# A two-layer attention and expert kernel: the down bias moved into the first expert loop, fewer merge instructions, the choice of experts in two groups, and constant matmuls in TensorE's pauses

## The chip, the cores and the metric

The kernel runs on one core of one Trainium2 chip. The metric is the device time of one execution in microseconds. The time of a kernel is the median of its runs; the profile is of one further execution, which has a span (first to last instruction) and a time of its own, a little longer than the span.

## The reference

There are 2048 tokens of width 256, in 16 batches of 128. Four blocks follow one another, each added to x:

```python
x = x + tanh(g_xattn[0]) * L0_xattn(layernorm(x), k, fside, ctx, ctx, 8)   # long filters by FFT, then mixing of 8 heads
x = x + tanh(g_ffn[0])   * L0_ffn(layernorm(x), ...)    # 32 experts, best 4 per token
x = x + tanh(g_xattn[1]) * L1_xattn(layernorm(x), ctx, mask)   # masked attention to the context of the batch
x = x + tanh(g_ffn[1])   * L1_ffn(layernorm(x), ...)    # 32 experts, up to 8 per token
```

The first expert block takes the 4 highest logits (with a router bias), weighs them by a softmax, and each expert gives `h @ w_down + b_down`. So a token's output holds the sum over its four experts of weight times `b_down`. The second expert block has no biases; it takes the 8 highest probabilities and keeps the first of them whose normalised running sum reaches 0.8.

## The kernel before

**Stages.** Convolution and mixing (stage A) for 16 tiles of 128 tokens; `prepare(0)`, the first router; `experts(0)`, the first expert loop; the merge with attention; `prepare(1)`; `experts(1)`; the end. PSUM is eight banks of 128 x 512 fp32 (`bank[0]` to `bank[7]`).

**First router (`prepare(0)`).** TensorE transposes the normalised tiles in pairs and multiplies them with the router (`all_transposes`, `logits`, L937 to L970); ScalarE copies the even pairs to SBUF, VectorE the odd ones (L1348 to L1352). VectorE then does the small `parameters()` (L1207), adds the router bias, takes the eight highest of each of 16 tiles (L1375), replaces the chosen ones by a mark (L1397) and makes the mask (L1400). TensorE issues `keep_warm(7)`, seven matmuls of a constant matrix of ones (L972, helper at L885), before it waits for the mask and sums it over tokens (L973). The rest lays out a table of work: which expert has how many tiles of tokens. Rows of x, of weights and of places go to a table in DRAM. `ranks()` on GpSimd gives each chosen pair of token and expert a place in `y_table`, which has four rows a token.

**First expert loop (`experts(0)`).** 40 steps here, each handles a pair of tiles of 128 gathered rows. `by_tiles` (L285) emits eight steps straight and then a hardware loop whose body has two steps, then some to empty the pipeline. The steps of all engines are skewed:

- TensorE (L1078), step v: `find_rows(v - 1)`, `x_turn(v - 3)`, `gate_up(v - 4)`, `h_turn(v - 5)`, `down(v - 6)`.
- VectorE (L1561): `mark(v)`, `index(v - 1)`, `first_half(v - 4)`, `weigh(v - 6)`, `second_half(v - 4)`. `weigh` (L1557) multiplies the down result by each row's weight, out of bank 6 or 7, and raises `s["y"]`.
- ScalarE (L806): `x_turned(v - 3)`, `sigmoid(v - 4)`, `h_turned(v - 5)`, `keep_weights(v - 2)`; the last one also writes `sel`, a matrix that picks expert e's bias (L781).
- GpSimd (L602): `gather(v - 1)` and `add_rows(v - 6)`, two indirect DMAs each.

`down` waits for `s["y"]` at v - 1 before it writes bank 6 + p, where p alternates:

```python
def down(v, p, e):
    pe.wait_ge(s["htc"], v + 1)
    wait(pe, s["y"], v - 1)
```

**The merge.** The down bias isn't in the loop. After it TensorE transposes the weights `cw` (L1114), ScalarE copies them (L824), and `bias(q, p)` (L1119) multiplies them with `down_b` for each pair q of batches. SP loads the four rows of each token from `y_table` (L365), with half of the context (`memory`, L369) behind the first and the fifth pair. GpSimd adds the four rows of a pair in three instructions (L629, `sum_rows`), and copies `home_rows` (L646) before the first. Each engine then walks over the eight pairs with `pairs(w, ...)`, which emits each function with a lag in w. The functions of one pair, in order: sums (GpSimd), `add_rows` (VectorE, L1591: bank 1, then the sum), `scales(1)` (GpSimd, L632), `normalise` (ScalarE), `turn_x`, `scores` (TensorE), `mask_scores` (VectorE), `exponent` (ScalarE), `turn_attn` (TensorE, L1149), a copy (ScalarE), `readout` (TensorE, L1157), `add_readout` (VectorE), `scales(2)`, `normalise`, `turn_route` and `route` (TensorE, L1175: the logits of the second router, all in bank 0).

**Second router (`prepare(1)`).** VectorE waits for all eight pairs' logits, then takes exponent (with ScalarE), sum, maxima of 16 tiles, the running sum of eight values, the replacements and the mask. All with one instruction over 16 tiles, except the maxima and replacements.

## Time and profile before

| what | value |
|---|---|
| median of 3 runs | 775.7 us (775.14 to 776.54) |
| profiled execution, its time | 774.35 us |
| profiled execution, its span | 772.6 us |
| mean granted TensorE clock | 0.921 of full speed |
| busy: TensorE matmul, VectorE, ScalarE, GpSimd | 79%, 65%, 31%, 66% of the span |

In the rows, PE is TensorE's matmuls and PEld its weight loads (they overlap), DVE is VectorE, ACT ScalarE, POOL GpSimd, SP the queue of DMAs. Times are microseconds from the first instruction; L12 is a line of the kernel. "out<-in" are names of buffers without numbers; several buffers share memory, so `toep`, `skipv`, `fold` or `scratch` appear far from where they are first used. Behind each instruction stands in brackets how long its engine had been idle and what ended that.

### The profile page before, as it was taken

What the parts mean: (1) busy time and instruction counts of PE and PEld (TensorE: products, weight loads), DVE (VectorE), ACT (ScalarE), POOL (GpSimd) and SP (SyncE); (2) the same over time, 40 slices, a digit from 0 to 9 for tenths busy, and PEclk for the clock granted to TensorE, in tenths of its full rate; (3) what the DMA queues carried; (4) which work ended last, traced back from release to release, by engine and by line L of the source; (5) the groups of instructions that cost most, each with busy time, mean ns of one, the idle gap of its engine ahead of it and who ended that gap; (6) DMA issues with size and microseconds to landing.
All of it is one profiled execution on the core that took longest, in us unless ns stands there. A gap on an engine that the chain in (4) does not pass through costs nothing.

```text
span 772.6 us, 13938 instructions
## 1 busy us (share of the span) xinstructions
PE 608.2 (79%) x3096; PEld 465.4 (60%) x3097; DVE 506.0 (65%) x1523; ACT 241.1 (31%) x785; POOL 506.9 (66%) x497
## 2 busy tenths in 40 slices
PE   4989999676877788787774776677999999999920
PEld 1444554643766666666652555534799888888820
DVE  5999998596777877878851566266556555555212
ACT  4441120140533334334321454302343333333200
POOL 5889996043677777777764986102468888888750
PEclk9999999898999999999986599568999999999985
DMA  8990003553232322222327933741244444444448
GB/s 280 398 382 0 1 10 154 152 147 79 76 103 76 96 74 82 82 83 90 96 84 297 401 138 126 243 112 38 63 76 77 79 81 80 72 78 74 74 45 326
DMA packets 49522, 96.98 MB, mean 126 GB/s; under 512 B 16964, under 2 KB 38085, under 8 KB 47184
## 3 DMA queue, kind: packets, MB, share of 16 engines
q1 hardware_dynamic: 30256, 62.35, 23.2%
q0 software_dynamic: 19200, 34.21, 20.1%
q8 instruction: 14, 0.23, 0.1%
q14 instruction: 20, 0.16, 0.1%
q10 hardware_dynamic: 32, 0.02, 0.0%
HBM read 71.65 MB, written 32.01 MB: 134 GB/s over the span
## 4 chain that ended last, share of the span: by engine, by line
DVE 25%; PE 19%; issue 19%; POOL 14%; DMA 13%; DVEq 5%; ACT 3%; SPq 1%; POOLq 0%; ACTq 0%
DMA acc<-X,idx_y 5%; PE bank L1043 4%; DVE scratch L1557 3%; DVEq L302 2%; POOL X L582 2%; DMA X<-table,idx_x 2%; POOL fold L514 2%; PE bank L1069 2%; POOL acc L598 2%; DVE xn L1508 2%; DVE found L1511 2%; POOL X L507 2%; PE bank L1052 2%; DVE vT L1535 1%; DMA wts<-y_table 1%
## 5 line engine op out<-in xcount | busy, mean ns | idle before, releaser
L598 POOL DMA_INDIRECT acc<-X,idx_y x60 | 95.5, 1592 | 25.1 <-issue 13.1
L582 POOL DMA_INDIRECT scratch<-table,idx_x x80 | 83.7, 1046 | 32.4 <-issue 22.1
L595 POOL DMA_INDIRECT y_table<-scratch,idx_y x80 | 80.6, 1008 | 28.0 <-issue 16.5
L902 PE MATMUL bank<-scratch,toep 128*128 128x512 f32 x192 | 88.7, 608 | 5.2 <-POOL scratch L498 2.5
L1043 PE MATMUL bank<-wts,scratch 128*128 x480 | 85.0, 330 | 2.2 <-issue 1.6
L1052 PE MATMUL bank<-wts,scratch 128*128 x320 | 81.9, 384 | 0.0
L582 POOL DMA_INDIRECT X<-table,idx_x x60 | 62.8, 1046 | 28.7 <-issue 14.9
L1043 PEld LDWEIGHTS bank<-wts,scratch 128*128 128x128 f32 x480 | 77.3, 190 | 7.0 <-issue 6.9
L902 PEld LDWEIGHTS bank<-scratch,toep 128*128 128x128 f32 x192 | 34.9, 193 | 48.3 <-issue 34.0
L1052 PEld LDWEIGHTS bank<-wts,scratch 128*128 128x128 f32 x320 | 55.9, 193 | 5.6
L1069 PE MATMUL bank<-wts,scratch 96*128 x240 | 56.7, 379 | 0.2 <-issue 0.2
L1018 PE MATMUL bank<-big,toep 128*128 x160 | 27.9, 297 | 28.3 <-DVE scratch L1516 18.3
L788 ACT ACTIVATE vT<-fold 128x256 f32<-128x256 f32 x40 | 16.7, 416 | 106.2 <-DVE fold L1525 106.2
L1557 DVE TENSOR_SCALAR X<-bank,X 128x256 f32<-128x256 f32 x60 | 26.3, 480 | 34.1 <-PE bank L1069 34.1
L1018 PEld LDWEIGHTS bank<-big,toep 128*128 128x128 f32 x160 | 21.2, 189 | 43.1 <-issue 43.0
L1069 PEld LDWEIGHTS bank<-wts,scratch 96*128 96x128 f32 x240 | 43.2, 190 | 5.2 <-issue 0.4
L776 ACT ACTIVATE X<-X (+1 forms) x120 | 24.6, 205 | 68.8 <-DMA X<-table,idx_x 67.1
L1497 DVE TENSOR_SCALAR toep<-iota_f,base,starts 16x128 f32<-16x128 f32 x80 | 26.5, 391 | 27.3 <-issue 27.3
L1074 PE MATMUL bank<-wts,mixed 128*128 x160 | 42.3, 389 | 0.0
L1298 DVE TENSOR_TENSOR prod<-bank,cols 128x512 f32<-128x512 f32 x64 | 40.9, 679 | 0.3 <-PE bank L902 0.3
L1013 PEld LDWEIGHTS bank<-big,scratch 128*128 128x128 f32 x240 | 32.1, 196 | 11.0 <-issue 9.8
L1013 PE MATMUL bank<-big,scratch 128*128 x240 | 33.2, 282 | 6.4 <-DVE scratch L1492 5.2
(258 smaller groups left out, 1353.5 us busy)
## 6 DMA issues: line engine op xcount, KB each, us to landing
wts<-in_experts SPq DMA_DIRECT2D x4, 3072.0 KB, 20.5
wts<-in_experts SPq DMA_DIRECT2D x4, 2560.0 KB, 9.4
wts<-y_table SPq DMA_DIRECT2D x8, 1024.0 KB, 13.0
table<-big SPq DMA_DIRECT2D x8, 512.0 KB, 3.1
cols<-in_ctx_cols SPq DMA_DIRECT2D x4, 512.0 KB, 8.4
big<-in_ctx_rows SPq DMA_DIRECT2D x4, 512.0 KB, 9.3
wts<-rev SPq DMA_DIRECT2D x4, 512.0 KB, 10.2
acc<-no_row SPq DMA_DIRECT2D x1, 2048.0 KB
```

Source lines behind the costliest of these rows:

```text
L582: g.indirect_dma_start(out=xt[:, p, t, :], out_offset=None, in_=table[m], in_offset=bass.IndirectOffsetOnAxis(ap=idx_x[:, p, t:t + 1], axi ...
L595: g.indirect_dma_start(out=y_table, out_offset=to, in_=y[:, p, t, :], in_offset=None, bounds_check=end, oob_is_err=False).then_inc(s[f"sc{ ...
L598: g.indirect_dma_start(out=acc[t], out_offset=to, in_=y[:, p, t, :], in_offset=None, bounds_check=end, oob_is_err=False, compute_op=ALU.add)\
L902: mm = t_.matmul(bank[n][:, :], toep[:, p, (lh - k) * P:(lh - k + 1) * P], kv[:, p, k, half * 512:(half + 1) * 512], start=(k == 0), stop= ...
L1013: mm = t_.matmul(bank[1][:, t * WT:(t + 1) * WT], marks_2[:, p, t, u, :], big[:, ds(e[n] * WT, WT)], start=(u == 0), stop=(u == 1))
L1018: mm = t_.matmul(bank[1][:, t * WT:(t + 1) * WT], marks[:, p, t, :], big[:, ds(e[t] * WT, WT)], start=True, stop=True)
L1043: mm = t_.matmul(bank[2 + p][:, t * 2 * P:t * 2 * P + 2 * I], xT_2[:, p, t * KB + k, u, :], wts[:, ds(e[n] * width + k * 2 * I, 2 * I)], s ...
L1052: mm = t_.matmul(dst, xT[:, p, (t * KB + k) * P:(t * KB + k + 1) * P], wts[:, ds(e[t] * width + k * 2 * I, 2 * I)], start=False, stop=(k = ...
L1069: mm = t_.matmul(bank[6 + p][:, t * D:(t + 1) * D], hT_2[0:I, p, t, u, :], wts[0:I, ds(e[n] * width + 4 * I, D)], start=(u == 0), stop=(u ...
L1074: mm = t_.matmul(bank[6 + p][:, t * D:(t + 1) * D], hT[0:I, p, t, :], wts[0:I, ds(e[t] * width + 4 * I, D)], start=True, stop=True)
L1298: v.tensor_tensor(prod[:, lh, half * 512:(half + 1) * 512].rearrange("p (n j) -> p n j", j=G), bank[n][:, :].rearrange("p (n j) -> p n j", ...
L1557: last = v.tensor_scalar(y[:, p, t, :], bank[6 + p][:, t * D:(t + 1) * D], wt_rows[:, ds(2 * v_ + t, 1)], None, ALU.mult)
```

## The change

1. *Down bias in the loop.* `down_b` becomes fp32r and holds a value's rounded part in its first 32 rows and the rest in the next 32; ScalarE rounds, VectorE subtracts, both at the end of `prepare(0)`. TensorE gets `down_bias`, first in each step, and `down` adds onto it. ScalarE's `sel` is written one step later (`select`). The transposes of `cw`, their copies and `bias` go.
2. *Merge.* One GpSimd instruction adds two rows to two; VectorE adds both results. The first scale stands ahead of the second pair's sum, the home copy after it. The first half of the context is loaded at the start of the expert loop.
3. *Choice in two groups.* First router: tiles 0 to 7, then 8 to 15. Second router: tiles 0 to 11 while the last two pairs are still being worked on, then 12 to 15, whose logits are in bank 1.
4. *Constant matmuls.* Six when the first sum is there, two in each turn w from 2 to 7.

```diff
@@ SP
+                    for n in range(2):
+                        sp.dma_start(down_raw[n * NE:(n + 1) * NE, :], down_bias0).then_inc(s_par2, 16)
                     moved = x_moved.rearrange("(t i b) d -> b i t d", t=NT, i=G)
...
                 sp.wait_ge(N[m]["tab"], 2)
+                if m == 0:
+                    sp.wait_ge(s_bias, 5)
+                    sp.dma_start(memory[0], ctx_batch[0:NB // 2, :, :].rearrange("b s d -> s b d")).then_inc(s_mem[0], 16)
...
-                        if q % 4 == 0:
...
+                        if q == NQ // 2:
+                            sp.dma_start(memory[1], ctx_batch[NB // 2:NB, :, :].rearrange("b s d -> s b d"))\
+                                .then_inc(s_mem[1], 16)
@@ GpSimd
+            def sum_rows(q, p):
+                two = y_rows[:, 2 * q:2 * q + 2, :, :]
+                pool.wait_ge(s_sums[q], 16)
+                g.tensor_tensor(two[:, :, 0:2, :], two[:, :, 0:2, :], two[:, :, 2:4, :], ALU.add).then_inc(C["hm"], 1)
...
-            pool.wait_ge(s_sums[0], 16)
-            g.tensor_copy(home_rows, home_f[:, :].unsqueeze(2).to_broadcast([P, NT, NE])).then_inc(C["hm"], 1)
             for w in range(-1, NQ + 2):
-                pairs(w, (sum_rows(2), -1), (sum_rows(1), -1), (scales(1), 0), (scales(2), 2), (sum_rows(0), -1))
+                if w == 0:
+                    scales(1)(0, 0)
+                    sum_rows(1, 1)
+                    g.tensor_copy(home_rows, home_f[:, :].unsqueeze(2).to_broadcast([P, NT, NE])).then_inc(C["home"], 1)
+                    continue
+                pairs(w, (sum_rows, -1), (scales(1), 0), (scales(2), 2))
@@ ScalarE
+                if m == 0:
+                    act.wait_ge(s_par2, 16 * 8)
+                    a.activation(down_b[0:2 * NE, :], down_raw, ACT.Copy).then_inc(s_bias, 1)
...
+                def select(v, p):
+
+                    e = experts_of(ACTIVATION, v)
+                    wait(act, s["db"], v - 1)
+                    for t in range(2):
+                        last = a.activation(sel[:, p, t, :], eye2[:, ds(e[t], 1)].to_broadcast([P, P]), ACT.Copy)
+                    last.then_inc(s["sel"], 1)
...
                     if due(v, over, 2):
                         keep_weights(v - 2, p)
+                    if m == 0 and due(v, over, 3):
+                        select(v - 3, 1 - p)
...
             for w in range(NQ + 3):
+                if w == NQ + 2:
+                    act.wait_ge(N[1]["e0"], 1)
+                    a.activation(lg[:, 0:NT - 4, :], lg[:, 0:NT - 4, :], ACT.Exp).then_inc(N[1]["e1"], 1)
@@ TensorE
                 if m == 0:
-                    pe.wait_ge(s_bias, 3)
+                    pe.wait_ge(s_bias, 5)
...
                 def down(v, p, e):
                     pe.wait_ge(s["htc"], v + 1)
-                    wait(pe, s["y"], v - 1)
                     if m == 1:
+                        wait(pe, s["y"], v - 1)
...
-                                       wts[0:I, ds(e[t] * width + 4 * I, D)], start=True, stop=True)
+                                       wts[0:I, ds(e[t] * width + 4 * I, D)], start=False, stop=(t == 1))
                     mm.then_inc(s["dn"], 1)
+
+                def down_bias(v, p):
+
+                    wait(pe, s["y"], v - 1)
+                    t_.matmul(bank[6 + p][:, :], sel[:, p, 0, :], down_pair[:, :, :], start=True, stop=False)
+                    mm = t_.matmul(bank[6 + p][:, D:2 * D], sel[:, p, 1, :], down_b[:, :], start=False, stop=False)
+                    mm.then_inc(s["db"], 1)
...
+                    if m == 0 and due(v, over, 5):
+                        down_bias(v - 5, 1 - p)
                     if due(v, over, 1):
                         find_rows(v - 1, 1 - p, of(1))
...
-            for w in range(-1, NQ + 3):
-                pairs(w, (turn_attn, 2), (turn_route, 3), (readout, 2), (turn_x, 1), (route, 3), (scores, 1), (bias, -1))
+            pe.wait_ge(C["hm"], 1)
+            keep_warm(6, 1)
+            for w in range(NQ + 3):
+                if 2 <= w < NQ:
+                    keep_warm(2, 1)
+                pairs(w, (turn_attn, 2), (turn_route, 3), (readout, 2), (turn_x, 1), (route, 3), (scores, 1))
@@ VectorE
+                if m == 0:
+                    first, second = slice(0, NT // 2), slice(NT // 2, NT)
+                    turned(1)
+                    validity()
+                    turned(3)
+                    parameters()
+                    turned(5)
+                    v.memset(routed[:, :, NE:], NONE[m])
+                    biased(0)
+                    turned(7)
+                    link(v.memset(top[:, first, K:8], NONE[m]))
+                    take(first)
+                    biased(1)
+                    link(v.memset(top[:, second, K:8], NONE[m]))
+                    take(second)
                 else:
...
+                    v.memset(routed[:, :, NE:], NONE[m])
+                    for of in (slice(0, NT - 4), slice(NT - 4, NT)):
+                        probabilities(of)
+                        highest(of)
+                        keep_to_threshold(of)
+                        take(of)
...
             prepare(0)
+            dve.wait_ge(s_bias, 4)
+            v.tensor_tensor(down_b[NE:2 * NE, :], down_raw[NE:2 * NE, :], down_b[NE:2 * NE, :].bitcast(fp32),
+                            ALU.subtract).then_inc(s_bias, 1)
             experts(0)
...
-                link(v.tensor_tensor(two, two, bank[1][:, :], ALU.add))
-                dve.wait_ge(C["hm"], 3 * q + 4)
+                dve.wait_ge(C["hm"], q + 1)
                 by_two = two.rearrange("p (j d) -> p j d", j=2)
-                v.tensor_tensor(by_two, by_two, y_rows[:, 2 * q:2 * q + 2, 0, :], ALU.add).then_inc(C["add"], 1)
+                link(v.tensor_tensor(by_two, by_two, y_rows[:, 2 * q:2 * q + 2, 0, :], ALU.add))
+                v.tensor_tensor(by_two, by_two, y_rows[:, 2 * q:2 * q + 2, 1, :], ALU.add).then_inc(C["add"], 1)
```

`down_pair` is `down_b` with 256 columns of zeros behind it, so that the first matmul of `down_bias` starts the whole bank. In the new `prepare`, `turned(n)` is the copy of transposed pair n, `biased(n)` adds the router bias to one half and takes its maxima, `take` makes the replacements, and `validity()` is the part of `parameters()` that reduces the mask.

## Rows read from the trace of the kernel before

**Rows 1.** Timeline, VectorE in the first loop: the weighing (start, duration, instruction)
```profile
225.78 0.87 DVE L1557 TENSOR_SCALAR scratch<-bank,scratch 128x256 f32<-128x256 f32 x2
...
311.48 0.87 DVE L1557 TENSOR_SCALAR scratch<-bank,scratch 128x256 f32<-128x256 f32 x2
...
316.44 0.87 DVE L1557 TENSOR_SCALAR scratch<-bank,scratch 128x256 f32<-128x256 f32 x2
...
379.95 0.87 DVE L1557 TENSOR_SCALAR scratch<-bank,scratch 128x256 f32<-128x256 f32 x2
```

**Rows 2.** Timeline, TensorE in the first loop
```profile
311.45 0.71 PE L1018 MATMUL bank<-big,toep 128*128 x4 [1.09 <-DVE scratch L1516]
...
314.62 1.03 PE L1074 MATMUL bank<-wts,mixed 128*128 x4
...
320.06 1.03 PE L1074 MATMUL bank<-wts,mixed 128*128 x4
322.23 0.71 PE L1018 MATMUL bank<-big,toep 128*128 x4 [1.14 <-issue]
```

**Rows 3.** Timeline, hand-overs between TensorE and VectorE, loop's start and end
```profile
203.83 1.03 PE L1074 MATMUL bank<-wts,mixed 128*128 x4
204.90 0.48 DVE L1557 TENSOR_SCALAR scratch<-bank,scratch 128x256 f32<-128x256 f32 x1
...
404.25 0.88 DVE L1557 TENSOR_SCALAR scratch<-bank,scratch 128x256 f32<-128x256 f32 x2
...
405.18 5.04 PE L1114 MATMUL bank<-ident,fold 128*32 128x128 f32 x32 [1.45 <-DVE scratch L1557]
```

**Rows 4.** Timeline, TensorE in the merge: transposes of the attention
```profile
433.45 0.69 PE L1149 MATMUL bank<-ident,scratch 128*128 128x128 f32 x2 [0.41 <-ACT scratch L848]
...
450.57 0.44 PE L1149 MATMUL bank<-ident,scratch 128*128 128x128 f32 x2 [2.62 <-ACT scratch L848]
...
458.46 0.44 PE L1149 MATMUL bank<-ident,scratch 128*128 128x128 f32 x2 [2.60 <-ACT scratch L848]
...
493.60 0.69 PE L1149 MATMUL bank<-ident,scratch 128*128 128x128 f32 x2 [2.08 <-ACT scratch L848]
```

**Rows 5.** Windows: length, busy time by engine, granted clock, DMA share, GB/s
```profile
424.00:440.00 16.00, 10.29 (x34) 7.73 (x35) 7.20 (x22) 5.81 (x12) 14.35 (x22) 0.50 1.04 413
```

**Rows 6.** Timeline, first router
```profile
154.75 6.17 PE L889 MATMUL bank<-ones 128*128 128x512 f32 x14
...
163.11 1.12 PE L973 MATMUL bank<-skipv,ones 128*128 128x512 f32 x2 [2.19 <-DVE skipv L1400]
...
165.70 0.68 DVE L1411 TENSOR_REDUCE n_e<-bank 128x32 f32<-128x512 f32 x1
...
178.72 5.65 PE L889 MATMUL bank<-ones 128*128 128x512 f32 x8 [0.27 <-DVE in_bp L1467]
```

**Rows 7.** Groups by form (busy, mean ns), then timeline: prices of the bias matmuls
```profile
L1050 PEld LDWEIGHTS bank<-in_bp,sel 128*128 128x128 f32 x80 | 15.3, 192 | 1.1
...
127.21 3.60 PE L889 MATMUL bank<-ones 128*128 128x512 f32 x8
```

**Rows 8.** Timeline, start of the merge
```profile
415.65 3.94 POOL L629 TENSOR_TENSOR wts<-wts 128x512 f32<-128x512 f32 x3 [0.15 <-POOL wts L646]
...
427.45 1.12 PE L1131 MATMUL bank<-ident,toep 128*128 128x128 f32 x4 [4.95 <-ACT toep L835]
```

**Rows 9.** Timeline, second router
```profile
505.30 8.78 PE L889 MATMUL bank<-ones 128*128 128x512 f32 x14
505.58 0.17 DVE L1358 MEMSET scratch<- 128x128 f32 x1 [6.68 <-PE bank L1175]
...
511.07 0.29 DVE L1382 TENSOR_REDUCE row<-top 128x16 f32<-128x128 f32 x1
...
517.52 0.69 DVE L1400 TENSOR_TENSOR skipv<-scratch 128x512 f32<-128x512 f32 x1
```

**Rows 10.** Timeline, VectorE's addition in the merge
```profile
467.06 1.31 DVE L1599 TENSOR_TENSOR X<-X,wts 128x512 f32<-128x512 f32 x1
```

163 lines of the change are left out of this document (65 added, 98 removed).

## The prediction

> **What bounds the kernel now.** I read the page's 40 slices first, then one timeline for each stage, then the spacing of repeated instructions. One core runs seven stretches in turn: mixing to 131 us, the first router to about 182, the first expert loop to 405, the merge to about 499, the second router to 539, the second expert loop to 750, and the end. Only the four in the middle are touched.
>
> The first expert loop is bound by VectorE and GpSimd, not by TensorE. The weighing of tile pairs (L1557) comes every 5.32 us: 29 spacings between 225.78 and 379.95 [rows 1]. Spacings alternate, since every second step turns the loop: 311.48 to 316.44 is 4.96, so the other of a pair is about 5.6. TensorE needs 4.20 us from a step's first matmul (L1018, 311.45) to the end of its last (L1074, 314.62 + 1.03) [rows 2] and pauses for the rest. The hand-overs between the two are short: `down` ends at 204.86 and the weighing that waited for it starts at 204.90; the last weighing ends at 405.13 and the matmul that waited for it starts at 405.18 [rows 3]. So 0.04 and 0.05 us.
>
> The merge is bound by a ring of short waits through all four engines: transposed attention, readout, addition, scale on GpSimd, normalisation, exponent, and the next pair's transpose (L1149). At full clock one turn takes 7.89 us, 450.57 to 458.46. All seven turns, 433.45 to 493.60, take 60.15 us, 8.59 each [rows 4], since TensorE runs at half clock in part of it: 0.50 granted from 424 to 440 us [rows 5].
>
> **The change, part by part.**
>
> *First router.* The choice of the first eight tiles moves into VectorE's waits for TensorE's transposes; so do the mask's reduction and the small parameters. Behind the last transpose there remain two halves of the replacements and the second half's sums and maxima, some 4 us, so the mask is ready about 158.7, 4.4 us earlier than now. But TensorE has 14 constant matmuls queued ahead of the one that needs the mask, and they end at 160.9 where the mask's matmul now starts at 163.11 [rows 6]. That one takes 1.12, so VectorE's next reduction (L1411) can start at 162.1 and not at 165.70 [rows 6]: 3.6 us earlier. At the end of the stage something is added: VectorE's subtraction for the down bias (hardly on the path), and TensorE's wait before its eight constant matmuls, now released at 178.7 by the input bias and taking 5.65 [rows 6], moves behind VectorE's last instruction: 1.5 us later in the stage. Two more small loads stand on SP ahead of 16 row moves; those and the load behind them still land before the table needs them. 3.6 less 1.6 gives **-2.0 us** (bounds 0 and -3.6).
>
> *First loop.* Each step gets two matmuls, fp32r, 512 and 256 columns, ahead of everything else on TensorE. They wait for s["y"], v - 1: as `down_bias(v - 5)` in step v that is the weighing of tile pair v - 7, which VectorE does in step v - 1, after `down(v - 7)`, the last thing TensorE did in step v - 1. The old wait stood in `down` and asked for a weighing one step older, so it never held. The new one closes a ring: TensorE's whole step, then the weighing, then TensorE's next step. Queued behind it are the row search, the transposes, gate and up, and `down`; VectorE waits for all of them.
>
> The price of the two matmuls: a weight load of L1050, the same kind, takes 0.19 [rows 7]. The second load hides behind the first stream, the second stream behind the next load. The trace has no fp32r matmul of 512 columns. A constant fp32 matmul of 512 columns is two instructions, 8 of them in 3.60 us at full clock [rows 7], so 0.45 each. Bounds: 0.38 (two loads alone) and 0.86 (0.19 + 0.45 + 0.22). L1050 is nearest, and it takes one instruction where fp32 takes two, so I count half of 0.45, rounded to 0.21: 0.40 together.
>
> The ring: 0.04 + 0.87 (two L1557) + 0.05 + 0.40 + 4.20 = 5.56 us. Where the loop turns, TensorE's own issue adds a little: L1018 at 322.23 came 2.17 after `down` began at 320.06 [rows 2], and the ring opens it 1.99 after (1.03 + 0.04 + 0.87 + 0.05). I add 0.15 to every second step: mean 5.63. Against 5.32 that is 0.31 x 29 = 9.0. The four spacings before them, 204.90 to 225.78 [rows 1, 3], grow from 5.22 to 5.56: 1.4. While the loop empties, the row search is gone, and I count 1.2. Together **+11.6 us**. Below it ends at 0 (the ring does not hold), above at about +28 (0.86 for the pair). ScalarE's `select`, one step later, should be done some 0.3 us before it is needed; the load of the memory rows (1 MB) falls into the start of the loop, where SP has nothing else to move.
>
> *Merge.* Gone: 16 transposes and four copies, which hid behind the load of the first rows anyway; the bias matmuls; the home copy ahead of the first sum; two of three sums. Each pair now has one GpSimd addition of 1024 elements a partition in place of three of 512, which took 3.94 for pair 0 [rows 8]. No such addition is in the trace here; 2.4 is my estimate, between one and two of the old 1.31. So sum 0 is ready at 417.3 instead of 419.6. The old order also put the second pair's sums ahead of the first scale; now the scale comes first, and the first transpose could start at 422.7 instead of 427.45 [rows 8]. TensorE however begins six constant matmuls (12 instructions) at 417.3. The next row prices them: 14 take 8.78 from half clock [rows 9], the first ones 0.85, the last 0.43. Twelve take about 7.5, to 424.8. From there the first pair runs at full clock: first attention transpose at 429.5, not 433.45: -4.0. Seven turns at 7.8 (7.89 less 0.1 of GpSimd queue) are 54.6, not 60.15: -5.5. The pauses' two constant matmuls, 1.7 us, fit ahead of L1149, before which TensorE idles 2.6 us [rows 4] with the bias matmuls still there. Together **-9.5 us** (bounds -12 and +1).
>
> *Second router.* VectorE is idle for 6.68 us until 505.58, from the last pair's statistics at 498.9, and the mask starts at 517.52 [rows 9]. Twelve tiles can now be chosen before the last logits are there, but the choice's small instructions, from 511.07 to the replacements at about 514.7, run twice. Adding them up for twelve and then four, the mask would start at 516.2: -1.3. The matmul behind it then finds TensorE closer to its constant matmuls and not at half clock: -0.9. **-2.2 us** (bounds +1 and -4).
>
> *Weighed against a rule.* VectorE's addition of two SBUF operands took 1.31 us at 467.06 with GpSimd's sums running [rows 10]. The Trainium skill, "SBUF — State Buffer", section "SBUF: two separate sides", says that a GpSimd operation holds the port pair it shares with VectorE for its whole length against a VectorE operation with two SBUF inputs. By that rule the longer sum, and a second such addition on VectorE in place of one that read PSUM, make these meetings dearer; by the rows they lie off the ring, since the pair being added is two ahead of the one read out. I count nothing.
>
> **The sum.** -2.0 + 11.6 - 9.5 - 2.2 = -2.1 us on the profiled execution (span 772.6, time 774.35). The median of the runs is 775.7, 1.35 above; I put the sum on it: **773.6**. A measurement of this kernel tells 0.2% from no change, 1.6 us.
>
> **The rivals.**
> 1. *The new ring in the loop doesn't hold* (the weighing is out of the way before TensorE gets there). Against: the order of both engines' steps and [rows 1 to 3]; for: 5.56 is only just above the longer spacings of 5.6. The loop costs 0: 775.7 - 13.7 = 762.0.
> 2. *Slower: the constant matmuls stand in the way.* If the clock falls back between the pauses, four instructions take 3.4 instead of 1.7 us, about the length of the hole, and the turns stay at 8.59. Place: TensorE ahead of L1149. With the first gain down to 2 us, the merge gives -2.0, the second router -1.3: 775.7 + 6.3 = 782.0. It decides where the granted clock of the merge stays under about 0.8. For it: 0.50 at 424 to 440 [rows 5]; against: 14 in a row raised it [rows 9].
> 3. *The port.* The two additions of each pair wait for GpSimd's sum and get on the ring, half a microsecond in each of eight turns, 4 us: 777.6. This is the rule above as a mechanism.
> 4. *The two groups give nothing.* TensorE's queued constants, the late bias wait and the doubled small instructions use up both gains, 4.2 us: 777.8.
>
> **Chances.** Forecast 0.52, rival 1 0.18, 2 0.15, 3 0.05, 4 0.10. Around the forecast the bounds spread some 4 us either way; of its 0.52, 0.31 are faster, 0.12 the same, 0.09 slower. Rival 1 is faster; 2 and 3 slower; of 4, 0.07 slower and 0.03 the same. Faster 0.49, same 0.15, slower 0.36. The range, 761.5 to 783, reaches rivals 1 and 2 and leaves out the dearer ends. The forecast's own range is 769 to 779.
>
> **What the profile after should show.** L1557's successor every 5.63 us, started each time by TensorE, and the new bias matmuls started by VectorE's weighing; a granted clock of 0.9 or more from 425 to the end of the merge; attention transposes 7.8 apart; the mask of the first router near 158.7 with its matmul at 160.9. Spacings of 5.3 in the loop, or a merge clock of 0.8, would make it wrong.

## The result, and the profile after

The changed kernel takes **793.7 us** (median of 4 runs, 791.97 to 794.83) beside 775.7: a ratio of 1.0229, 95% interval 1.0206 to 1.0252. It is 18 us slower where 2 us faster was forecast, and it lies outside the range of 761.5 to 783. The execution profiled below took 794.83 us, the longest of the four, with a span of 793.1.

Both traces cut at the same events, in us of the span (the columns are before, after, the difference, and the prediction's term; the weighing is cut from start to start, so its last 0.87 us stand in no row):

```
stretch                                                 before   after   diff.  predicted
mixing stage, to the end of its last convolution        126.05  128.08   +2.0      0
from there to the first row search                       58.16   55.65   -2.5   -2.0
first row search to the first weighing (the fill)        20.69   25.97   +5.3      0
first to last of 40 weighings                           199.35  214.71  +15.4  +11.6
end of the last weighing to first attention transpose    28.33   25.33   -3.0   -4.0
seven turns of the attention transposes                  60.15   64.37   +4.2   -5.5
last attention transpose to the next row search          46.86   45.92   -0.9   -2.2
from there to the end                                   232.11  232.18   +0.1      0
```

So three stretches carry the loss: the fill, the loop, and the turns of the merge, which was to pay for them.

**The loop.** Timeline of the kernel after, two steps (L1585 is the weighing, L1085 and L1086 the new bias matmuls, L1022 the row search, L1078 `down`), and behind them the 5th and the 34th weighing, which answer to [rows 1]:

```profile
266.46 0.87 DVE L1585 TENSOR_SCALAR scratch<-bank,scratch 128x256 f32<-128x256 f32 x2
...
267.39 0.50 PE L1085 MATMUL bank<-down_pair,sel 128*128 128x512 f32 x1 [1.24 <-DVE scratch L1585]
...
267.84 0.61 PE L1022 MATMUL bank<-big,toep 128*128 x4
...
270.90 1.03 PE L1078 MATMUL bank<-wts,mixed 128*128 x4
...
272.10 0.88 DVE L1585 TENSOR_SCALAR scratch<-bank,scratch 128x256 f32<-128x256 f32 x2 [0.28 <-PE bank L1078]
...
273.03 0.51 PE L1085 MATMUL bank<-down_pair,sel 128*128 128x512 f32 x1 [1.10 <-DVE scratch L1585]
...
273.49 0.61 PE L1022 MATMUL bank<-big,toep 128*128 x4
...
232.17 0.87 DVE L1585 TENSOR_SCALAR scratch<-bank,scratch 128x256 f32<-128x256 f32 x2
...
397.34 0.87 DVE L1585 TENSOR_SCALAR scratch<-bank,scratch 128x256 f32<-128x256 f32 x2 [0.28 <-PE bank L1078]
```

The brackets show the ring closed: the weighing starts after `down`, the bias matmul after the weighing, and TensorE sat idle for 1.1 to 1.2 us before it. `down` ends at 271.93; 0.17 to the weighing, 0.88 for it, 0.05 to the bias matmul, 0.46 to the row search, and 4.09 from a row search (267.84) to the end of `down`: 5.65, and the spacing 266.46 to 272.10 is 5.64. The next one is 5.79. The 29 spacings are 165.17 us, 5.70 each, where they were 5.32.

**The fill.** The changed kernel while the pipeline fills: ScalarE's selection, the input bias matmul that waited for it, two windows with the clock (busy us by engine, the clock is the third number from the end), and then the whole fill of the kernel before:

```profile
200.96 0.51 ACT L786 ACTIVATE sel<-eye 128x128 fp32r x2 [0.42 <-issue]
201.61 0.36 PE L1054 MATMUL bank<-in_bp,sel 128*128 128x256 f32 x1 [0.81 <-ACT sel L786]
```

```profile
core 0: us, PE busy (x) PEld busy (x) DVE busy (x) ACT busy (x) POOL busy (x), PEclk, DMA share, GB/s
190.00:193.00 3.00, 1.37 (x8) 0.94 (x8) 1.30 (x7) 0.91 (x3) 2.00 (x3) 1.00 0.31 88
...
195.00:200.00 5.00, 5.00 (x15) 4.19 (x16) 0.76 (x2) 1.94 (x3) 1.99 (x2) 0.50 0.37 103
```

```profile
184.20:204.90 20.70, 16.07 (x85) 11.55 (x83) 13.95 (x51) 7.54 (x25) 10.27 (x10) 1.00 0.24 66
```

TensorE waits for the selection, and it does its first gate and up matmuls at half clock, where the trace before has 1.00 throughout.

**The merge.** First the timeline of the start and of one long turn (L625 GpSimd's sum, L1646 and L1671 small VectorE instructions, L893 constants, L1148 the attention transposes), with the transpose that ends the fourth turn behind it; then the seven turns as windows:

```profile
437.26 7.91 PE L893 MATMUL bank<-ones 128*128 128x512 f32 x12 [14.53 <-POOL wts L625]
...
451.06 2.35 POOL L625 TENSOR_TENSOR wts<-wts 128x1024 f32<-128x1024 f32 x1
...
452.12 1.31 DVE L1646 TENSOR_TENSOR rinv<-rinv,valid_t 128x2 f32<-128x2 f32 x1
...
456.14 3.50 PE L893 MATMUL bank<-ones 128*128 128x512 f32 x4
...
457.06 2.35 POOL L625 TENSOR_TENSOR wts<-wts 128x1024 f32<-128x1024 f32 x1
...
457.30 2.13 DVE L1671 TENSOR_SCALAR smax<-smax 128x2 f32<-128x2 f32 x1
...
459.46 0.40 ACT L849 ACTIVATE scratch<-scratch,smax 128x128 f32<-128x128 f32 x1 [1.24 <-DVE smax L1671]
...
460.40 0.44 PE L1148 MATMUL bank<-ident,scratch 128*128 128x128 f32 x2 [0.75 <-ACT scratch L849]
...
488.41 0.44 PE L1148 MATMUL bank<-ident,scratch 128*128 128x128 f32 x2 [0.47 <-ACT scratch L849]
```

```profile
450.61:460.40 9.79, 7.88 (x23) 4.45 (x23) 8.50 (x18) 3.92 (x10) 7.95 (x11) 0.65 1.00 420
460.40:468.65 8.25, 6.11 (x34) 4.20 (x35) 6.79 (x23) 4.30 (x11) 5.32 (x9) 1.00 0.15 35
468.65:478.64 9.99, 7.61 (x34) 5.60 (x34) 6.64 (x13) 4.41 (x11) 6.00 (x10) 0.83 0.57 236
478.64:488.41 9.77, 9.26 (x35) 6.97 (x35) 6.09 (x18) 4.41 (x11) 5.18 (x9) 0.65 0.01 3
488.41:496.66 8.25, 6.11 (x34) 4.20 (x35) 6.79 (x23) 4.30 (x11) 3.56 (x9) 1.00 0.14 30
496.66:505.38 8.72, 5.70 (x30) 5.02 (x31) 3.21 (x12) 4.30 (x11) 2.65 (x8) 0.71 0.88 303
505.38:514.98 9.60, 7.52 (x30) 6.74 (x31) 3.22 (x12) 4.41 (x11) 1.42 (x4) 0.50 0.83 279
```

Three things are seen. Turns at clock 1.00 take 8.25 us and the others up to 9.99; the mean clock is 0.75, where 0.9 was expected. VectorE's instructions of two elements, 0.16 and 0.17 us elsewhere, take 1.31 and 2.13 while GpSimd sums; the exponent waited 1.24 us for the second, the scaling of the highest score. And TensorE was never late: ahead of each of the eight attention transposes it had been idle for 0.47 to 3.02 us, and waited for the exponent. The last two turns, 8.72 and 9.60 us, have no constants in them (these stand in w from 2 to 7 alone), and they run as slowly as those of the kernel before (8.68 and 9.60).

### The profile page after: what moved, and what is told of

The parts are those of the page before. It is cut to its first block, busy times and chain, and to the rows that moved or that the text cites. A ratio compares the mean times of both kernels' runs of the same rounds, so it can differ in the third digit from the quotient of the medians.

```text
span 793.1 us, 14056 instructions
## 1 busy us (share of the span) xinstructions
PE 630.6 (80%) x3148; PEld 477.6 (60%) x3149; DVE 517.2 (65%) x1545; ACT 244.7 (31%) x783; POOL 496.8 (63%) x481
## 4 chain that ended last, share of the span: by engine, by line
PE 42%; DVE 18%; issue 14%; DMA 11%; POOL 8%; DVEq 3%; ACT 3%; SPq 0%; POOLq 0%; ACTq 0%
PE bank L906 7%; PE bank L1056 6%; PE bank L1047 5%; DMA X<-table,idx_x 4%; DMA acc<-X,idx_y 3%; PE bank L1078 3%; PE bank L1073 3%; DVE scratch L1585 3%; PE bank L1031 2%; POOL acc L598 2%; PE bank L1085 2%; PE bank L1156 2%; POOL X L582 1%; DMA scratch<-acc 1%; PE bank L916 1%
## 5 line engine op out<-in xcount | busy, mean ns | idle before, releaser
L582 POOL DMA_INDIRECT X<-table,idx_x x60 | 62.8, 1047 | 28.9 <-issue 15.8
L893 PE MATMUL bank<-ones 128*128 128x512 f32 x100 | 56.7, 710 | 16.4 <-POOL wts L625 14.5
L1073 PE MATMUL bank<-wts,scratch 96*128 x240 | 58.4, 388 | 0.2 <-issue 0.2
L1085 PE MATMUL bank<-down_pair,sel 128*128 128x512 f32 x40 | 20.4, 510 | 42.6 <-DVE scratch L1585 42.6
L1585 DVE TENSOR_SCALAR X<-bank,X 128x256 f32<-128x256 f32 x60 | 26.3, 479 | 37.8 <-PE bank L1073 37.8
L1525 DVE TENSOR_SCALAR toep<-iota_f,base,starts 16x128 f32<-16x128 f32 x80 | 27.2, 404 | 27.3 <-PE bank L1022 22.6
L893 PEld LDWEIGHTS bank<-ones 128*128 128x128 f32 x100 | 21.6, 232 | 37.9 <-issue 37.7
L1085 PEld LDWEIGHTS bank<-down_pair,sel 128*128 128x128 f32 x40 | 7.6, 190 | 58.0 <-DVE scratch L1585 57.9
L1078 PE MATMUL bank<-wts,mixed 128*128 x160 | 41.1, 380 | 0.0
## 6 DMA issues: line engine op xcount, KB each, us to landing
wts<-y_table SPq DMA_DIRECT2D x8, 1024.0 KB, 11.6
```

Source lines behind the costliest of these rows:

```text
L582: g.indirect_dma_start(out=xt[:, p, t, :], out_offset=None, in_=table[m], in_offset=bass.IndirectOffsetOnAxis(ap=idx_x[:, p, t:t + 1], axi ...
L893: t_.matmul(bank[of][:, :].rearrange("p (c n) -> p c n", c=4), ones[:, :], wide, start=True, stop=True)
L1073: mm = t_.matmul(bank[6 + p][:, t * D:(t + 1) * D], hT_2[0:I, p, t, u, :], wts[0:I, ds(e[n] * width + 4 * I, D)], start=(u == 0), stop=(u ...
L1078: mm = t_.matmul(bank[6 + p][:, t * D:(t + 1) * D], hT[0:I, p, t, :], wts[0:I, ds(e[t] * width + 4 * I, D)], start=False, stop=(t == 1))
L1085: t_.matmul(bank[6 + p][:, :], sel[:, p, 0, :], down_pair[:, :, :], start=True, stop=False)
L1585: last = v.tensor_scalar(y[:, p, t, :], bank[6 + p][:, t * D:(t + 1) * D], wt_rows[:, ds(2 * v_ + t, 1)], None, ALU.mult)
```

## The experiments

Three theories. *Rings*: the wait ahead of the bias matmuls, and ScalarE's later selection, each hold the loop. *Clock*: the merge's long turns are turns at half clock. *Port*: they come from GpSimd and VectorE shutting each other out. All results, with each run's own profile, which is one execution (fill, mean of the 29 spacings, last weighing to first attention transpose, the seven turns and their mean clock; the ratio is to the kernel before on the same chip):

```
run   fill   spacing  start  turns  clock  ratio    95% interval
bef.  20.69  5.32     28.33  60.15  0.78
aft.  25.97  5.70     25.33  64.37  0.75   1.0229   1.0206 to 1.0252
e1    25.88  5.81     25.22  64.50  0.81   1.0262   1.0226 to 1.0298
e2    25.33  5.68     25.25  69.32  0.54   1.0319   1.0289 to 1.0350
e3    25.05  5.66     22.00  60.19  0.83   1.0157   1.0131 to 1.0182
e4    26.08  5.70     25.32  62.75  0.83   1.0217   1.0182 to 1.0253
e5    21.06  5.28     25.04  64.40  0.81   0.9967   0.9946 to 0.9987
e6    23.72  5.74     24.93  64.49  0.81   1.0258   1.0220 to 1.0295
e7    26.61  5.68     25.00  60.88  0.77   1.0233   1.0202 to 1.0263
e8    22.08  5.54     27.81  61.47  0.80   1.0123   1.0094 to 1.0153
e9    22.13  5.40     27.82  61.80  0.80   0.9970   0.9950 to 0.9991
e10   25.20  5.67     25.49  60.69  0.88   1.0149   1.0128 to 1.0169
e11   25.32  5.69     24.58  64.40  0.81   1.0210   1.0187 to 1.0233
e12   21.06  5.28     24.44  62.89  0.83   0.9950   0.9929 to 0.9970
e13   21.06  5.28     25.26  58.83  0.97   0.9921   0.9892 to 0.9951
e14   21.00  5.29     25.21  62.23  0.86   0.9924   0.9897 to 0.9951
e15   22.56  5.28     25.41  58.48  0.96   0.9913   0.9882 to 0.9945
e16   25.17  5.65     22.32  57.85  0.94   1.0073   1.0044 to 1.0101
e17   22.51  5.28     25.14  59.17  0.96   0.9928   0.9903 to 0.9953
e18   23.92  5.67     25.09  59.49  0.93   1.0152   1.0120 to 1.0183
```

### The loop

**e1**, the bias matmuls moved:

```diff
-                    if m == 0 and due(v, over, 5):
-                        down_bias(v - 5, 1 - p)
                     if due(v, over, 1):
                         find_rows(v - 1, 1 - p, of(1))
...
                         gate_up(v - 4, p, of(4))
+                    if m == 0 and due(v, over, 5):
+                        down_bias(v - 5, 1 - p)
```

> The changed kernel with one edit: the two bias matmuls of a step of the first loop stand behind gate and up instead of ahead of the row search, so that their wait for the weighing no longer holds the whole step. Ring theory: weighings come every 5.3 us again instead of 5.70, the stretch from the first to the last first weighing is 200 us and not 214.7, and the kernel takes 779 us. Rival (the two matmuls cost by their own time on TensorE, wherever they stand): spacing 5.6 or more, 790 us.

The spacing did not fall, it is 5.81, and the kernel takes 795.5 us. The timeline of e1 names another releaser:

```profile
283.54 0.51 ACT L786 ACTIVATE sel<-eye 128x128 fp32r x2 [0.43 <-issue]
...
284.39 0.35 PE L1054 MATMUL bank<-in_bp,sel 128*128 128x256 f32 x1 [0.94 <-ACT sel L786]
```

Gate and up wait 0.94 us for the selection. The change had moved it one step later, to the end of ScalarE's step, behind a copy that waits for TensorE's transpose of h and behind the kept weights: a second ring, just under the first. Moving the bias opened one and pushed h's transpose, and with it the selection, later.

**e5** opens both. The input bias gets its selection as early as in the kernel before, the down bias one of its own (`sel_b`, in place of a buffer that another one can share):

```diff
 def keep_weights(v, p):
...
+    if m == 0:
+        wait(act, s["gu"], v - 1)
+        for t in range(2):
+            last = a.activation(sel[:, p, t, :], eye2[:, ds(e[t], 1)]...)
...
+def select_b(v, p):        # ScalarE, step(v): select_b(v - 4, p), ahead of keep_weights
+    wait(act, s["db"], v - 1)
+    for t in range(2):
+        last = a.activation(sel_b[:, p, t, :], eye2[:, ds(e[t], 1)]...)
```

> The changed kernel with both suspected rings of the first loop opened: the bias matmuls stand behind gate and up, and they read a selection of their own, so that ScalarE makes the one for the input bias as early as in the kernel before (beside the kept weights of two tiles back). It costs ScalarE two more copies a step. Theory (two rings, one through the weighing and one through ScalarE's late selection, and the fill held by the second): spacing 5.3 us, from the first row search to the first weighing 22 us instead of 25.97, 775 us. Rival (two more matmuls a step cost their time wherever they stand): spacing 5.6 or more, 790 us.

Spacing 5.28, fill 21.06, 773.6 us: as the theory said. The two bias matmuls and two more copies cost nothing that can be seen once nothing waits in a ring. **e6** is e5 with the bias matmuls back ahead of the row search:

> The changed kernel with the bias matmuls ahead of the row search, where the change put them, but with two selections, the one for the input bias made early. Theory: the ring through the weighing alone holds the step, so the spacing stays at 5.6 to 5.7 us, while the fill falls from 25.97 us to 22 or less; 788 us. Rival (only the late selection matters): spacing 5.3 us, 775 us.

5.74: the ring through the weighing is enough by itself. Its time was 793.5, not 788, as the fill fell only to 23.72. That isn't this ring, which can't act before there is a weighing. In e6 TensorE waits twice in the fill for the down bias's own selection, which stands ahead of the row search there:

```profile
197.18 0.50 PE L1092 MATMUL bank<-down_pair,sel_b 128*128 128x512 f32 x1 [1.66 <-ACT sel_b L792]
...
202.31 0.50 PE L1092 MATMUL bank<-down_pair,sel_b 128*128 128x512 f32 x1 [1.45 <-ACT sel_b L792]
```

What the late selection alone does is seen in e18 (below), which has the changed kernel's loop and had its whole fill at full clock:

```profile
193.60 0.36 PE L1054 MATMUL bank<-in_bp,sel 128*128 128x256 f32 x1 [0.80 <-ACT sel L786]
...
198.39 0.36 PE L1054 MATMUL bank<-in_bp,sel 128*128 128x256 f32 x1 [1.30 <-ACT sel L786]
```

```profile
182.50:206.50 24.00, 17.15 (x89) 12.33 (x87) 14.24 (x52) 7.78 (x24) 11.95 (x12) 1.00 0.28 84
```

Its fill is 23.92. So of the 5.3 us some 3.2 are there at full clock, behind waits for the selection, and 2.0 come with the half clock. Whether the late selection brings the half clock about is not shown: nine of the ten profiles that have it show a stretch at 0.50 in the fill, but so do four of the ten without it (e8, e9, e15 and e17, with fills of 22.1 to 22.6, where the kernel before has 20.69 and e5 21.06).

**e8** puts the wait alone into the kernel before, and no matmul:

```diff
+                    if m == 0 and due(v, over, 5):
+                        wait(pe, s["y"], v - 6)
                     if due(v, over, 1):
                         find_rows(v - 1, 1 - p, of(1))
```

> The kernel before with nothing added but the changed kernel's wait: TensorE waits for the weighing of the tile pair seven steps back ahead of a step's row search. Theory: the ring is then 0.04 + 0.87 + 0.05 + 4.20 = 5.16 us and 0.15 more in every second step, below the 5.32 that the loop takes anyway, so nothing changes: spacing 5.3 to 5.35, 774 us. Rival (the wait alone is what costs): spacing 5.5 or more, 785 us.

This one fell to the rival: 5.54 and 785.2 us. Its timeline shows which terms were short (L1074 `down`, L1559 the weighing, L1018 the row search):

```profile
312.98 1.03 PE L1074 MATMUL bank<-wts,mixed 128*128 x4
...
314.17 0.88 DVE L1559 TENSOR_SCALAR scratch<-bank,scratch 128x256 f32<-128x256 f32 x2 [0.28 <-PE bank L1074]
...
315.29 0.71 PE L1018 MATMUL bank<-big,toep 128*128 x4 [1.28 <-DVE scratch L1559]
```

`down` ends at 314.01, the weighing starts 0.16 later, ends at 315.05, and the row search starts 0.24 after it. The hand-overs of 0.04 and 0.05 in [rows 3] were taken where the pipeline fills and where it empties; here they are 0.16 and 0.24 (0.34 in every other step), and the ring is 5.48 or 5.58 with 4.20 in it for TensorE. So the wait alone costs 0.22 us of the 0.38 that each step got longer. In front of the bias matmul the second hand-over is 0.05 again; why it is 0.24 in front of the row search stays open.

**e4** moves two loads back:

> The changed kernel with two loads moved back, which act in two separate stages: SP waits for GpSimd's constants ahead of the loads of the third chunk, as in the kernel before, and the first memory rows are loaded in the merge, as before, not at the start of the loop. Theory of the load (1 MB collides with the first gathers): from the first row search to the first weighing 21 us instead of 25.97. Rival (TensorE's clock fell to 0.50 there by chance of its pauses, with no part of the load): still 25 us or more. For the mixing stage: it ends at 126 us instead of 128.1 if the dropped wait let loads collide, and at 128 if it is the run's own variation. 787 us if both theories hold, 793 if none.

The fill stays at 26.08 without the megabyte of memory rows: the load costs nothing there that can be seen, as the prediction had it. The mixing stage ended at 125.86 here; but in e8, where nothing ahead of the loop differs from the kernel before, it ended at 128.06, and elsewhere between 125.9 and 128.4. The 2.0 us of the table are the run's own.

### The merge

**e2** takes the constants out of the merge (`keep_warm(6, 1)` and the two in each pause):

> The changed kernel without the constant matmuls of the merge, both the twelve at its start and the four in each pause. Port theory (GpSimd's longer sum shuts out VectorE's small instructions, and the constants do little): the seven turns of the attention transposes stay near 64 us, within 2 us, and the kernel is within 3 us of 793.7. Rival (the constants stand in the way of the chain): the turns fall to 60 us or less, 789 us. Second rival (the constants do hold the clock up): the turns grow to 68 us, 798 us.

The port theory's number and the rival's "in the way" both miss; the second rival holds. Six of seven turns run at half clock, as these windows of e2 show:

```profile
458.09:468.39 10.30, 7.52 (x30) 6.74 (x31) 6.08 (x18) 4.41 (x11) 5.17 (x9) 0.50 0.00 2
468.39:478.68 10.29, 7.51 (x30) 6.71 (x31) 6.08 (x18) 4.41 (x11) 5.17 (x9) 0.50 0.65 255
```

So the constants are worth 5 us, and not enough of them were added. The start is as long with them (25.33) as without (25.25). They are not free everywhere: in five turns of e3, e5 and e7, all at a clock of 0.62 or 0.63, the constants ran right up to the attention transposes and left no pause. In the changed kernel and in e10 no turn was like that. **e10** has three in each pause:

> The changed kernel with three constant matmuls in each pause of the merge instead of two (0.86 us more at full clock). Theory (the clock is what is left of the long turns): the mean granted clock over the seven turns rises from 0.75 to above 0.85, the turns take 60 us instead of 64.4, 790 us. Rival (the pauses are too short for six instructions, which then stand ahead of the attention's transposes): the turns grow to 66 us or more, 796 us.

60.69 at a clock of 0.88, 786.2 us: the theory holds.

**e3** and **e16** cut GpSimd's sum to 16 of 1024 elements, with two and with three constants:

```diff
-g.tensor_tensor(two[:, :, 0:2, :], two[:, :, 0:2, :], two[:, :, 2:4, :], ALU.add)
+g.tensor_tensor(two[:, :, 0:2, 0:4], two[:, :, 0:2, 0:4], two[:, :, 2:4, 0:4], ALU.add)
```

> The changed kernel with GpSimd's sum of the gathered rows cut to 16 of its 1024 elements a partition (the rest of that sum is left out), all waits kept. Port theory: VectorE's scaling of the highest score takes 0.2 us in every turn instead of up to 2.15, its product with the validity 0.16 instead of 1.31, and the seven turns take 55 to 57 us instead of 64.4, so 785 us. Rival (TensorE's half clock makes the long turns): those two instructions get short, but the turns stay above 61 us, 790 us.

> The changed kernel with three constant matmuls in each pause and GpSimd's sum cut to 16 of 1024 elements (the rest of that sum is left out). Theory (clock and sums together are the whole of the missed turns): five turns of 8.2 or less and a mean clock near 0.9, the seven in 57 to 58 us, 781 us. Rival (something else is left): 60 us or more.

In e3 no small VectorE instruction is held up any more, and the turns are 60.19: the rival's side of the line is 61, the theory's 57, so neither quite. Its time was 786.0, and 3.3 us of its gain lie ahead of the turns. e16 tells more (57.85, 782.1 us, as its theory had it): with the clock at 1.00 its turns are those of e13, which has the full sums, but for the first. First windows of e13, then of e16:

```profile
427.20:436.36 9.16, 5.81 (x25) 3.26 (x25) 7.79 (x23) 3.82 (x10) 8.31 (x11) 1.00 1.04 440
436.36:444.60 8.24, 6.96 (x36) 4.57 (x37) 5.56 (x18) 4.30 (x11) 5.65 (x10) 1.00 0.19 52
```

```profile
445.00:453.14 8.14, 5.75 (x26) 3.19 (x24) 6.45 (x23) 3.81 (x10) 4.17 (x10) 1.00 1.02 424
453.14:461.39 8.25, 6.96 (x37) 4.58 (x37) 5.53 (x18) 4.30 (x11) 4.03 (x10) 1.00 0.68 268
```

At full clock the sum costs 1.0 us in the first turn and nothing in the next ones. **e7** writes the highest scores to PSUM, so that their scaling reads no SBUF; **e11** makes the sum in two halves:

> The changed kernel with the highest scores of a pair written to PSUM, so that VectorE's scaling of them (one small instruction, up to 2.15 us while GpSimd sums) has no SBUF source. Port theory: it takes 0.2 us in every turn, the long turns lose 1.2 us each, the seven turns take 60 to 62 us instead of 64.4, 791 us. Rival (it waits for something else than the port that GpSimd and VectorE share): its longest stays above 0.8 us and the turns at 64.

> The changed kernel with GpSimd's sum of a pair made as two instructions of 512 elements a partition instead of one of 1024. Port theory (VectorE is shut out for the whole of one GpSimd instruction): no small VectorE instruction takes above 1.35 us, where one took 2.15, and the turns lose 1 to 3 us, 62 us, 792 us. Rival (it is the total work of GpSimd that counts): turns unchanged at 64 or longer by 0.2 each.

In e7 the scaling takes 0.16 us in every turn and the turns 60.88 at a clock of 0.77, as the theory has it. The kernel's time did not move (792.2), but the two profiles are single executions, e7's the shortest of its four and the changed kernel's the longest, so how much of the 3.5 us is there in the others is open. In e11 the scaling is short too, but the turns are 64.40. In e1, e4 and e6, which touch nothing of the merge but a load in e4, it was never held up (at most 0.21 us), and the turns were 64.5, 62.8 and 64.5. So the scaling isn't the only victim. In those runs GpSimd's second scale is: the last instruction of a pair, L635, twice 0.27 us, is stretched when it meets VectorE's additions, as in e1:

```profile
484.69 1.52 POOL L635 TENSOR_SCALAR shift<-mv,rstd 128x1 f32<-128x1 f32 x2
```

All turns of the kernels with the changed merge, put in order by their mean clock and by what was held up in them, scaling above 0.8 us or the last pair of L635 (e17 and e18 are left out, they come below):

```
                                    clock 0.96 to 1.00   0.80 to 0.85     0.62 to 0.65    0.50
neither                             7.74 (2 turns)       8.49-8.95 (13)   8.84-9.13 (5)   9.60 (9)
one of the two L635 (0.70-0.81)     8.14-8.25 (22)       9.39-9.48 (7)
both L635 (1.15 to 1.56 together)   8.90-9.29 (17)       9.80-9.94 (4)
the scaling (0.86 to 2.25)                               9.97-10.03 (3)   9.76-9.78 (2)   10.3 (4)
```

In no column do two rows overlap. The 17 turns at clocks between these columns had neither (8.58 to 8.95 us at 0.69 to 0.76, 7.68 to 7.75 at 0.87 to 0.94). The table sorts turns, it is no experiment, and what stands in one row differs in other ways too (the turns of 7.74 have no additions and no sum). But with e7 it says that both the clock and the meetings lengthen a turn. The changed kernel had its scaling held up in three of its seven turns, 9.78, 9.99 and 9.76. Like turns with neither took 8.84 to 9.13 and 8.49 to 8.95, so an estimate from these rows gives the port 2.3 to 3.4 of the 9.7 us by which the turns passed the forecast.

**What is left at full clock**: 8.25 where [rows 4] have 7.89. Timeline of e10 in such a turn (L635 GpSimd's shift, L1628 VectorE's first addition, now of two SBUF operands where it read PSUM):

```profile
463.46 1.00 POOL L635 TENSOR_SCALAR shift<-mv,rstd 128x1 f32<-128x1 f32 x2
463.57 0.18 DVE L1671 TENSOR_SCALAR smax<-smax 128x2 f32<-128x2 f32 x1
463.65 0.68 DVE L1628 TENSOR_TENSOR X<-X,wts 128x512 f32<-128x512 f32 x1
...
464.50 1.09 ACT L836 ACTIVATE big<-X,shift,rstd 128x256 f32<-128x256 f32 x2 [3.09 <-POOL shift L635]
```

The pair of shifts takes 1.00 us, 0.50 undisturbed; normalisation waits for it and the exponent stands behind that on ScalarE. The sixth turn, in which VectorE has no additions left, takes 7.74 at full clock in e13, e15, e17 and e18. **e17** (with the mended loop) and **e18** (with the changed one) hold the additions back until that scale is done, by `wait(dve, C["r2"], q - 2)` in `add_rows`:

> The mended loop with three constants in each pause, and VectorE's two additions of a pair's sums wait until GpSimd has made the second scale of the pair three back. Theory (these additions shut GpSimd out of the port, and its scale is on the ring): GpSimd's shift takes 0.27 us each time again, full-clock turns 7.8 us instead of 8.25, the seven turns 56 us instead of 58.8, 768 us. Rival (the additions get on the ring themselves by waiting): turns of 8.25 or more.

> The changed kernel with three constants in each pause (786.2 us when run) and the same wait ahead of VectorE's additions, the first loop as changed. Theory: full-clock turns 7.8 us, the seven in 57.5 us instead of 60.7, 783.5 us. Rival: turns of 8.25 or more, 786 us or more.

The shift is back at 0.50, but the rival holds: turns of 8.57, and 769.7 and 787.2 us. In e18 the addition now meets the sum itself and is late:

```profile
478.05 0.50 POOL L635 TENSOR_SCALAR shift<-mv,rstd 128x1 f32<-128x1 f32 x2
478.51 2.35 POOL L625 TENSOR_TENSOR wts<-wts 128x1024 f32<-128x1024 f32 x1
...
478.65 2.75 DVE L1629 TENSOR_TENSOR X<-X,wts 128x512 f32<-128x512 f32 x1 [0.84 <-POOL shift L635]
```

An addition of 0.69 us takes 2.75. So the two engines' meetings are shown both ways; that the shift's 0.5 us is the whole step from 7.89 to 8.25 is argued, not shown, since no run frees the shift without delaying the addition.

### The groups, and the versions

**e9** is the kernel before with the choice in two groups in both routers and nothing else:

> The kernel before with the choice of experts in two groups alone, in both routers (with VectorE's reordered waits for transposes, and the last four tiles' logits in a bank of their own); bias, merge and loads stay as before. Theory: the mask's matmul of the first router comes 3 to 4 us earlier after the end of the mixing stage than now (37.1), the mask of the second router 1 us earlier after the last attention transpose (23.9), and the kernel takes 3 us less than before. Rival (the groups give nothing, queued constants eat the gain): 0 us.

From the mixing stage to the mask's matmul it gained 1.9 us (37.06 to 35.16), less than expected; to the first row search 3.1, and after the last attention transpose 1.0. The time is 773.2 us, a ratio of 0.997: the groups pay by themselves, and e5, which has the bias and the merge as well, is no further down (0.9967).

**e12** to **e15** add to e5: the PSUM scores and halved sums (e12), three constants (e13), three and the PSUM scores (e14), four constants (e15).

> The kernel with the bias behind gate and up and two selections (773.6 us when run), with the highest scores in PSUM and GpSimd's sum in two halves as well. If the merge's losses are those of the port, its turns fall from 64.4 to 60 or 61 us and it takes 770 us, 0.7% less than the kernel before. Rival (the phase of the clock decides the turns, whatever VectorE waits for): turns at 62 to 65, 773 us.

> The kernel with the bias behind gate and up and two selections (773.6 us when run), and three constant matmuls in each pause of the merge instead of two. Theory: the loop as in that kernel (spacing 5.28), the merge's turns 61 us instead of 64.4, 770 us, 0.6% less than the kernel before. Rival (the clock's phase is what decides, by where the loop ends): turns at 64, 773.5 us.

> As the one with three constants and a mended loop, with the highest scores of a pair in PSUM too, so that their scaling can't be shut out. Theory (where the clock is up, the victims decide): turns 1 to 2 us shorter than in that one, 769 us. Rival (the scaling isn't shut out any more once the clock is up, as in the run with three constants alone): no difference, 770 us.

> As the one with three constants and a mended loop, but with four in each pause: 8 instructions, 3.6 us at full clock, where TensorE's pause is about 2.7 to 3. Theory (they begin to stand in the way): clock above 0.9, full-clock turns 8.5 instead of 8.25, turns 62 us, 771 us. Rival (they fit): turns 60 us or less, 769 us.

e12's turns are 62.89, so its theory of 60 or 61 fell and the rival's 62 to 65 holds, though the time is 771.9. e13 is 0.8% below the kernel before (770.5 beside 776.2 us), and its interval lies below 1; its turns are 58.83 at a clock of 0.97. Its profiled execution, 765.1 us, was the shortest of its six, so those turns may flatter it. The PSUM scores add nothing to it: e14 has turns of 62.23 at a clock of 0.86, and the same ratio. Four constants, e15, still fit: 58.48, with 0.39 us of idle time left ahead of the transposes in four turns.

## Why the prediction was wrong

- **First router, -2.0**: right in sum, -2.5 measured, -3.1 in e9. Counted from the mixing stage, VectorE's reduction behind the mask's matmul came 4.7 us earlier (3.6 forecast), and what stands behind it took 2.2 longer (1.6 forecast).
- **The loop, +11.6**: the mechanism was right, the ring closed where the text put it, and rival 1 fell. Sizes were off. The hand-over to the weighing is 0.17 us and not 0.04; the pair of matmuls is 0.46 and not 0.40, TensorE's step 4.09 and not 4.20: 5.70 a step for 5.63, or 11.0 us for 9.0. The emptying cost 2.8 for 1.2, the first four spacings 1.6 for 1.4.
- **The step that failed in the loop** is "ScalarE's `select`, one step later, should be done some 0.3 us before it is needed". It has no slack in the fill (TensorE waited 0.34 and 0.81 us for it), and no term of the sum stood for the fill: 5.3 us. In e5, with the early selection and the bias behind gate and up, the fill is 21.06. e18 puts 3.2 of the 5.3 us at full clock; the 2.0 of half clock can't be laid to the selection for certain. Behind gate and up (e1) the late selection holds the running loop as well.
- **Ahead of the merge's turns, -4.0**: -3.0 measured. The twelve constants took 7.91 for 7.5, and the first transposes of x waited for them until 445.00. From their end to the first attention transpose it was 5.4 us, where 4.7 were counted.
- **The step that failed in the merge** is that the constants of the pauses hold the clock up: "seven turns at 7.8 are 54.6". They fit, as the text says, but the clock was 0.75 and the turns took 64.4. The last two turns, 18.3 us where 15.6 were counted, have no constants at all, and the trace before already had them at clocks of 0.75 and 0.50. With three constants, e10 has 60.7 and e13 58.8. The other 4.2 us of e13 against 54.6 are 1.8 for turns of 8.25 instead of 7.8, 1.35 in the first, and 1.15 in the last, 8.95 at a clock of 0.81.
- **Rival 2** had the sign, and its condition, a clock under 0.8, was met; but its mechanism fell: TensorE had idled at least 0.47 us ahead of every attention transpose of the changed kernel, so the constants did not stand in the way there, and without them (e2) the turns are 69.3.
- **"I count nothing" for the port** was wrong too. [rows 10] show a held-up addition that was off the ring. The trace before has a held-up instruction on the ring as well, 1.8 us earlier: the scaling of the highest score, for which the exponent waits.

```profile
465.23 1.20 DVE L1641 TENSOR_SCALAR smax<-smax 128x2 f32<-128x2 f32 x1
```

The changed kernel made such meetings longer (2.13 to 2.15 us), and put another addition of two SBUF operands next to GpSimd's second scale, which is on the ring too. The Trainium skill, "SBUF — State Buffer", section "SBUF: two separate sides", calls the shared port pair an exclusive lock that the first comer of VectorE and GpSimd keeps for its whole instruction, and names VectorE operations in a two-port mode beside those with two SBUF inputs. The traces agree in both directions: 2.13 for 0.17 us, 1.31 for 0.16, 2.75 for 0.69 on VectorE, 1.00 for 0.50 on GpSimd.

- **Second router, -2.2**: the mask came 1.0 us earlier (1.3 predicted); the 0.9 for the matmul behind it did not come, it took 2.07 us before and 2.08 after, and from mask to row search it is 22.94 and 23.00.

Fill 5.3, loop 3.8, start 1.0, turns 9.7 and second router 1.3 over the forecast, and 2.0 of the run's own in the mixing stage, less 0.5 in the first router, are the 22.6 us between -2.1 and +20.5 of the profiled span.

## What to carry to other kernels

Before a wait is put at the head of an engine's step, write down the ring that it closes, with hand-overs taken from the running loop and not from its start or end; and look for the next ring just below it (here the selection), since mending one alone gives nothing. An operation moved one step later in a skewed pipeline has to be priced in the fill as well, behind whatever stands ahead of it in its engine's queue. Constants that keep the clock up are to be judged by the granted clock of each repeated stretch: too few leave half of the turns slow, and so do stretches that were left without any. Before a meeting of VectorE and GpSimd is priced at nothing, look in the trace at every small instruction on the ring, not only at the large one that shows.

## What was not expected of the hardware

- In the pauses of the merge the number of constant matmuls moved the mean granted clock: none 0.54, two 0.75 to 0.83, three 0.86 to 0.97, four 0.96; turns took 10.3 us at 0.50 (in e2, where the scaling was held up for 0.9 us or more as well) and 8.25 at 1.00. The Trainium skill, "TensorE: Matmul & The Clock Gate", section "Part 1: The HAM clock gate (the "warmup" mystery)", says that throttled is the default and activity releases it; e2, without constants, agrees, with 0.50 in six of its seven turns.
- A VectorE instruction of two elements with one SBUF source took 2.13 us beside a GpSimd sum of 2.35, and 0.16 with its source in PSUM (e7). Two GpSimd instructions of one element a partition took 1.52 instead of 0.5 beside two VectorE additions (e1).
- In the first loop a hand-over from VectorE to TensorE took 0.05 us ahead of the bias matmul, and 0.24 or 0.34 ahead of the row search (e8).
